# GpSimd's sums of the state products one per scan step, started at the end of the scan; two PSUM copies on ScalarE

**Profiler page.** How to read it: one execution, slowest core, us unless ns; L and a number is a source line. 1 busy time by engine, 2 the same in 40 slices (tenths; PEclk the granted TensorE clock), 3 DMA queues, 4 the chain that set the end, 5 groups by cost and what they waited for, 6 DMA issues and landing times.

```text
span 1124.8 us, 15933 instructions
## 1 busy us (share of the span) xinstructions
PE 1039.5 (92%) x6048; PEld 411.4 (37%) x6048; DVE 760.1 (68%) x1202; ACT 674.9 (60%) x1132; POOL 197.7 (18%) x119
## 2 busy tenths in 40 slices
PE   5799998988999999999999989999989978989998
PEld 2233333335333333333333334443333323334443
DVE  2687326348999999999999521137898999881110
ACT  4687525346078888888888773467476745524331
POOL 0222631006000000000000000002445433440000
PEclk9899999999999999999999999999999999999999
DMA  8000000038940330312000000000000000000000
GB/s 270 1 2 1 1 0 1 0 128 235 299 87 4 64 58 10 65 23 45 8 5 7 8 1 0 1 1 0 1 0 1 0 1 0 1 10 1 10 9 10
DMA packets 31202, 38.37 MB, mean 34 GB/s; under 512 B 7964, under 2 KB 22300, under 8 KB 30744
## 3 DMA queue, kind: packets, MB, share of 16 engines
q1 hardware_dynamic: 31128, 37.37, 13.1%
HBM read 23.23 MB, written 13.86 MB: 33 GB/s over the span
## 4 chain that ended last, share of the span: by engine, by line
PE 48%; DVE 25%; ACT 6%; issue 3%; POOL 1%; DVEq 0%; ACTq 0%; POOLq 0%
PE PS L1510 16%; DVE ffn L926 15%; PE PS L1038 6%; PE PS L1014 4%; DVE PS L1063 2%; PE PS L1495 2%; PE PS L1498 2%; DVE arena L1723 2%; PE PS L1521 2%; ACT arena L1048 2%; PE PS L1577 1%; PE PS L1080 1%; DVE arena L1714 1%; PE PS L916 1%; DVE arena L1732 1%
## 5 line engine op out<-in xcount | busy, mean ns | idle before, releaser
L1048 ACT ACTIVATE arena<-PS 128x384 f32<-128x384 f32 (+1 forms) x512 | 257.8, 547 | 83.2 <-PE PS L1014 71.5
L926 DVE CUSTOM_DVE_ANT_0 ffn<-PS,XP 128x1024 bf16<-128x1024 f32 x256 | 300.7, 1217 | 3.1 <-PE PS L916 3.0
L916 PE MATMUL PS<-arena 48*128 48x512 bf16 (+3 forms) x704 | 172.8, 324 | 5.6 <-DVE MX L926 5.5
L1014 PE MATMUL PS<-arena 50*128 50x512 bf16 (+3 forms) x640 | 168.6, 319 | 1.5 <-ACT arena L1048 1.3
L1038 PE MATMUL PS<-arena 128*32 128x256 f32 x2048 | 162.4, 394 | 1.0
L1540 ACT ACTIVATE arena<-PS,w_scl 128x512 f32<-128x512 f32 x64 | 43.6, 687 | 137.7 <-PE PS L1510 137.5
L1510 PE MATMUL PS<-arena,w_h2T 128*128 128x512 f32 x256 | 116.5, 601 | 0.0
L1510 PE MATMUL PS<-arena,w_h1T 128*128 128x512 f32 x256 | 115.3, 594 | 0.4 <-DVE arena L1549 0.4
L1723 DVE TENSOR_TENSOR_SCAN arena<-arena 128x512 f32<-128x512 f32 x64 | 87.5, 1367 | 0.3
L1014 PEld LDWEIGHTS PS<-arena 50*128 50x128 bf16 x640 | 50.3, 94 | 101.5 <-ACT arena L1048 70.7
L1757 POOL TENSOR_TENSOR arena<-arena 128x512 f32<-128x512 f32 x32 | 56.5, 1766 | 155.0 <-DVE arena L1732 155.0
(11 more groups left out here) (228 smaller groups left out, 1577.3 us busy)
## 6 DMA issues: line engine op xcount, KB each, us to landing
arena<-scr SPq DMA_DIRECT2D x64, 192.0 KB, 5.6
scr<-arena SPq DMA_DIRECT2D x16, 384.0 KB, 5.3
scr<-arena SPq DMA_DIRECT2D x16, 256.0 KB, 4.7
scr<-arena SPq DMA_DIRECT2D x16, 128.0 KB, 3.2
XP<-xT SPq DMA_DIRECT2D x1, 1024.0 KB, 4.9
w_h1T<-h1T SPq DMA_DIRECT2D x1, 1024.0 KB, 6.4
w_h2T<-h2T SPq DMA_DIRECT2D x1, 1024.0 KB, 8.3
arena<-MH SPq DMA_DIRECT2D x64, 4.0 KB, 1.7
```

The source lines that it names most:

```text
L916: mm = t.matmul(PS[:, bank, k0 - lo:k1 - lo], packed(m, g, v, slice(q * P, (q + 1) * P), KP), packed(m, g, 2 + v, slice(k0, k1), KP), star ...
L926: v.tensor_tensor_reduce(JUNK[:, u % 2, :], PS[:, bank:bank + 2, :].rearrange("p a b -> p (a b)"), STRIP[:, at:at + S], 1.0, -3.0e38, ALU. ...
L1014: mm = t.matmul(PS[:, score_bank(T, i), at:at + b_ - a_], packed(n, g, 2 + v, slice(kt * P, (kt + 1) * P), KP + MROWS), packed(n, g, v, sl ...
L1048: nc.scalar.activation(PT[:, T % 2, score_head(T, i), a0_:a1_], PS[:, score_bank(T, i), a0_:a1_], ACT.Exp).then_inc(s_free, 1)
```

**Old kernel.**

| what | value |
|---|---|
| time, median of three runs | 1128.75 us |
| profiled execution, its time / its span | 1126.67 us / 1124.8 us |
| PE, DVE, ACT, POOL busy over the span | 1039.5, 760.1, 674.9, 197.7 us |
| 810 to 850 us: PE, DVE, ACT, POOL busy of 40 | 36.49, 38.73, 23.36, 17.54 us |
| 850 to 890 us: the same | 37.71, 35.55, 26.00, 19.12 us |
| 950 to 1008 us, of 58 | 53.58, 49.35, 29.13, 29.41 us |
| 1008 to 1125 us, of 117 | 112.61, 15.37, 34.80, 0.55 us |

**Computes.**

```python
proj = einsum(layer_norm(u), in_proj_w)          # x, z, dt_raw, res, B, C, sg
xc = silu(conv1d(x) + conv_b)                    # depthwise, 4 taps
dt = softplus(dt_raw); A = -exp(A_log)           # 16 states a channel
def step(hstate, t_in):
    dt_t, B_t, C_t, sg_t, x_t = t_in
    dA = exp(dt_t[..., None] * A)
    hstate = dA * hstate + dt_t[..., None] * B_t[:, None, :] * x_t[..., None]
    y_t = sum(hstate * C_t[:, None, :], axis=-1)
    s_t = mean(hstate * sigmoid(sg_t)[:, None, :], axis=1)
    return (hstate, (y_t, s_t))
y = group_norm(ys + xc * D) * silu(z)
out = einsum(concatenate([y, s_seq]), out_proj_w) + res + u
```

**Change tried.** GpSimd's additions of a step are split up: in place of two or three in a row behind the fourth product of a group, every step has one, and each waits until that step's scan is done (`m_st`). The eight product buffers stay. Three additions of the last group follow the last step. ScalarE takes over two copies out of PSUM, of the raw step size and of B and C in bf16; the softplus then waits for the absolute value alone. The additions of the first layer norm (`carry_pool`) move by some steps.

```diff
@@ m_evict_xdt_act and after it
             nc.scalar.activation(DU[:, chunk(c)], PS[:, m_bank(c, 1), :], ACT.Abs).then_inc(m_abs, 1)
+            nc.scalar.copy(DT[:, chunk(c)], PS[:, m_bank(c, 1), :]).then_inc(m_dt, 1)
+
+        def m_evict_bc_act(a, c):
+            a.wait_ge(m_p, 5 * c + 3)
+            nc.scalar.copy(BCP[:, chunk(c)], PS[:, m_bank(c, 2), :]).then_inc(m_bc, 1)
@@ m_conv_dve
-            v.wait_ge(m_abs, c + 1)
-            v.tensor_copy(DT[:, at], PS[:, m_bank(c, 1), :]).then_inc(m_dt, 1)
@@ m_bc_dve
-            v.wait_ge(m_p, 5 * c + 3)
-            v.tensor_copy(BCP[:, at], bc).then_inc(m_bc, 1)
@@ m_softplus_act
-            a.wait_ge(m_dt, c + 1)
+            a.wait_ge(m_abs, c + 1)
@@ step_pool
+        def behind_scan(g, u):
+            g.wait_ge(m_st, min(u + 1, NU))
+
+        def pair_pool(g, q, i):
+            s = quad_products(q)
+            g.wait_ge(m_hc, 4 * q + 2 * i + 2)
+            nc.gpsimd.tensor_tensor(s[2 * i], s[2 * i], s[2 * i + 1], ALU.add).then_inc(m_pair, 1)
+
+        def quad_pool(g, q):
+            s = quad_products(q)
+            c, k = divmod(q, 4)
+            g.wait_ge(m_pair, 2 * q + 2)
+            if k == 0:
+                if c >= 2:
+                    g.wait_ge(m_y, 2 * (c - 1))
+                nc.gpsimd.tensor_tensor(YA[:, c % 2, :], s[0], s[2], ALU.add).then_inc(m_hp, 1)
+            else:
+                nc.gpsimd.tensor_tensor(s[0], s[0], s[2], ALU.add).then_inc(m_quad, 1)
+
+        def sum_pool(g, q):
+            c, k = divmod(q, 4)
+            if k > 0:
+                y = YA[:, c % 2, :]
+                g.wait_ge(m_quad, 3 * c + k)
+                g.wait_ge(m_hp, q)
+                nc.gpsimd.tensor_tensor(y, y, quad_products(q)[0], ALU.add).then_inc(m_hp, 1)
+
         def step_pool(g, u):
-            q, i = divmod(u, 4)
-            c, k = divmod(q, 4)
-            s = [HC[:, (4 * q + k) % 8, :] for k in range(4)]
-            y = YA[:, c % 2, :]
-            if i in (1, 3):
-                g.wait_ge(m_hc, u + 1)
-                nc.gpsimd.tensor_tensor(s[i - 1], s[i - 1], s[i], ALU.add).then_inc(m_pair, 1)
-            if i == 3:
...
+            behind_scan(g, u)
+            if u % 4 == 3:
+                pair_pool(g, u // 4, 0)
+            elif u % 4 == 0 and u >= 4:
+                pair_pool(g, u // 4 - 1, 1)
+            elif u % 4 == 1 and u >= 5:
+                quad_pool(g, (u - 5) // 4)
+            elif u % 4 == 2 and u >= 6:
+                sum_pool(g, (u - 6) // 4)
@@ late_act, chunk 0 (chunks 1 to 3 alike, ahead of m_evict_sg_act)
             m_evict_xdt_act(a, 0)
+            m_evict_bc_act(a, 0)
             m_evict_sg_act(a, 0)
@@ late_pool: after which step each carry_pool stands
-            carry 1 after step 7, carry 2 after step 25, carry 3 after step 43
+            carry 1 after step 6, carry 2 after step 38, carry 3 after step 54
+            pair_pool(g, 15, 1)
+            quad_pool(g, 15)
+            sum_pool(g, 15)
             group_root_pool(g, 1)
```

More of the change, by code:

```diff
@@ L1747, in collect_dve, with quad_products @@
                                    op0=ALU.add, op1=ALU.mult).then_inc(m_y, 1)
-        def step_pool(g, u):
-            q, i = divmod(u, 4)
-            c, k = divmod(q, 4)
-            s = [HC[:, (4 * q + k) % 8, :] for k in range(4)]
-            y = YA[:, c % 2, :]
-            if i in (1, 3):
-                g.wait_ge(m_hc, u + 1)
-                nc.gpsimd.tensor_tensor(s[i - 1], s[i - 1], s[i], ALU.add).then_inc(m_pair, 1)
-            if i == 3:
[L1759 to L1768, removed]
+        def quad_products(q):
+            return [HC[:, (4 * q + k) % 8, :] for k in range(4)]
@@ L2022, in late_act @@
                 if u == 11:
+                    m_evict_bc_act(a, 1)
                     m_evict_sg_act(a, 1)
@@ L2047, in late_act @@
                 if u == 28:
+                    m_evict_bc_act(a, 2)
                     m_evict_sg_act(a, 2)
@@ L2073, in late_act @@
                 if u == 45:
+                    m_evict_bc_act(a, 3)
                     m_evict_sg_act(a, 3)
@@ L2178, in late_pool @@
             carry_pool(g, 0)
-            for u in range(8):
+            for u in range(7):
                 step_pool(g, u)
             carry_pool(g, 1)
-            for u in range(8, 26):
+            for u in range(7, 37):
+                step_pool(g, u)
+            group_root_pool(g, 0)
+            for u in range(37, 39):
                 step_pool(g, u)
             carry_pool(g, 2)
[L2185 to L2188, removed]
+            for u in range(39, 55):
                 step_pool(g, u)
             carry_pool(g, 3)
-            for u in range(44, NU):
+            for u in range(55, NU):
                 step_pool(g, u)
+            pair_pool(g, 15, 1)
+            quad_pool(g, 15)
+            sum_pool(g, 15)
             group_root_pool(g, 1)
```

**Predicted.** TensorE and VectorE were taken to bound the scan's stretch in turn. VectorE's 13 us back, less 2, leaves 11 us, two thirds reaching the end: 1128.75 - 7.5 = 1121.3 us, between 1114 and 1128.5 us.

**Effect.** Change in run time: -0.65%.

The changed kernel took 1120.29 us (median of seven runs, 1119.04 to 1125.52) against 1128.75 us for the kernel before (seven runs, 1125.37 to 1132.53): ratio 0.9935, 95% interval 0.9913 to 0.9958. Run again later beside the kernel before it had 0.9940, 0.9917 to 0.9963. It is faster by about 0.65%, or 7.3 us by that ratio; the two medians lie 8.5 us apart.

What follows compares the result with a forecast made beforehand.

Steps and rivals of the forecast that it cites:

- VectorE gets some 13 us back: In the scan's stretch: about 6 us from scans, perhaps 3 from convolution and product, 4 at most from copies.
- the net 11 us: VectorE's 13 us back less about 2 us for closer additions; the part in TensorE-bound steps is lost.
- Scans, 6 us forecast before the cost of close following: Over 64 steps, the mean scan of 1.367 us is 0.09 above the free one: about 6 us.
- Convolution and product, 3 us forecast: Product of step size and input averages 1.170 us against 0.69 for copies; four, with the convolution, give perhaps 3 us.
- That the scan behind an addition is held until it ends: A scan starting 0.61 us into a GpSimd addition takes 1.75 us against 1.28, so seems held until the addition ends.
- The close following costs 0.05 to 0.1 us a step, 2 us in all: Where nothing else stands between two scans, the addition holds the next by 0.05 to 0.1 us: about 2 us.
- The copies, up to 4 us of VectorE, landing where ScalarE has idle time: Six copies of 0.69 us leave VectorE, 4 us at most; ScalarE takes them, about 0.6 us each, when idle.
- Two thirds of VectorE's saving reach the end: Of the net 11 us, two thirds counted as reaching the end, 7.5 us; savings in TensorE-bound steps are lost.
- The strongest way to a slower kernel: Scans held 0.15 us or more in nearly all steps (some 10 us), ScalarE's copies delaying softplus and decays: near 1132 us.

Runs made afterwards that it cites:

- the kernel before with thin additions: Kernel before the change, with GpSimd's additions cut to 8 of 512 columns, number and order of instructions kept; ratio 0.9954 (0.9936 to 0.9971).

**Why the prediction was right, and where its terms were off.**

*What was forecast:* VectorE gets some 13 us back, loses 2 to the closer additions, and two thirds of the net 11 us reach the end: 1121.3 us. Measured: 1120.29 us, ratio 0.9935 (0.9913 to 0.9958), 7.3 us faster. Direction and time were right; some of the terms were not, and their errors cancelled.

*The main cause.* The additions' place gives the gain. With the additions alone moved to the end of the scan (both copies left on VectorE) the kernel took 0.9950 of the time before (0.9933 to 0.9967); with the copies alone moved, 0.9992 (0.9973 to 1.0011). In the kernel before, ten of 64 scans took 1.70 to 2.28 us, against 1.21 to 1.28 for a free one. GpSimd made two or three additions in a row behind every fourth product, and four of the ten scans came due while the second or third of them ran. One came due while an addition of the layer norm ran, and five while a pair addition ran that had started behind a product, with nothing of its row ahead of it. Now 54 of 60 additions start 0.08 us after a scan ends, beside two VectorE operations that read one tensor from PSUM, and no scan is over 1.35 us. Cutting the additions of the kernel before to 8 of 512 columns gave 0.9954 (0.9936 to 0.9971), so within these intervals the new place wins all that their contention cost.

*Scans, 6 us forecast before the cost of close following:* low. The 64 scans went from 87.5 to 81.4 us, 6.1 us less, and that is after this cost (1.2 us, below), so 7.3 us before it. The forecast took 1.28 us for a free scan; in half of the chunks a free one takes 1.21 to 1.24 us.

*Convolution and product, 3 us forecast:* low. The convolution's nine taps (its multiply-and-add operations) went from 8.5 to 6.8 us, the four products of step size and input from 4.7 to 2.8, and the convolution's first multiplication from 2.5 to 1.6: 4.5 us. In step 11, where the taps of the second chunk stand, two of the three took 1.64 us each before and 0.75 with the additions alone moved, and the step went from 9.54 to 7.57 us.

*That the scan behind an addition is held until it ends:* right but for the last 0.1 to 0.2 us, and shown from both sides. When an addition began first, the scan was held (1.90 us with the additions started behind the product); when a scan began first, the addition took 2.2 to 2.3 us and the scan its usual 1.27. The Trainium skill, page "SBUF — State Buffer", section "Who interferes with whom", says that a VectorE instruction with two SBUF inputs contends with a GpSimd instruction that reads SBUF, and that issue order decides which of two contending engines waits. These traces agree: for the scan (1.90 us), for the taps of the convolution (1147 ns on average in place of 752, with the copies alone moved) and for an operation of one column (1.25 us in place of 0.16).

*The close following costs 0.05 to 0.1 us a step, 2 us in all:* the price is right, 0.06 us in 21 scans, so 1.2 us. In the time it cannot be seen: the changed kernel with additions of 8 columns took 0.9944 (0.9921 to 0.9968), against 0.9940 (0.9917 to 0.9963) for the changed kernel itself on the same chip; a cost of 2 us would lie within these intervals too.

*The copies, up to 4 us of VectorE, landing where ScalarE has idle time:* they did free VectorE, and hardly moved the end. Alone they gave 0.08%, which is within the interval of nothing; on top of the moved additions 0.10 to 0.15%, which these runs cannot tell from nothing either. The traces show two things that took from them. With the additions in their old place, the freed time went in part to the convolution, whose taps then met the additions more (1147 ns for 950): VectorE's busy time from the first to the last scan fell by 1.8 us, where six copies of 0.69 us left. With the additions moved, VectorE came to the first change of chunk sooner and stood 2.75 us waiting for the softplus, which ScalarE could not start sooner as its activation ahead of it had waited 4.47 us for TensorE. TensorE then waited 3.43 us for VectorE, and ran the next matmuls at the lower clock. Compared with the trace of the additions alone, what the copies bring in the other steps (1.8 us) is nearly lost in this one step (1.7 us). Whether the low clock is due to the copies stays open. It stood at that place in the three traces of the changed kernel (one of them with additions of 8 columns) and in the one with the copies alone moved (0.72 over 6 us). But it also stood there in the kernel before with additions of 8 columns, which leaves the copies on VectorE, and not in the one with the additions behind the product, which has them on ScalarE.

*Two thirds of VectorE's saving reach the end:* too many. VectorE's busy time from the first to the last scan fell by 15.6 us, more than the 11 forecast, and 7.3 came out, about half. (Two thirds of 11 are 7.3 us; the forecast took 7.5.) The larger saving and the smaller share cancelled, so that the time came out so near is in part luck. With the additions alone moved it was about half as well, 5.6 of 11.5 us. For the copies the share is not known, as their 0.9 us (of 1.8 us of busy time, moved alone) is within the interval of nothing.

*The strongest way to a slower kernel* had each scan held by 0.15 us or more and the softplus delayed by ScalarE's copies, and did not come. The scans were held by 0.06 us. VectorE's operation behind the softplus of the second chunk started 52.0 us after the first scan before, and 51.3 us after it in both traces of the changed kernel; VectorE waits for it at that place because it comes sooner. But the gain was less robust than the forecast said. With the additions still one per step and the copies still on ScalarE, but each addition started behind the product, a change of one semaphore, the kernel took 0.9994 of the time before (0.9973 to 1.0015).

**What to carry to other kernels.**

Where GpSimd and VectorE work side by side, look at what VectorE does in the 1.3 us after the event that starts the GpSimd instruction, and tie the start to the event that is nearly always followed by enough VectorE work that was not held here: operations that read one tensor from SBUF and one from PSUM. Work with both inputs in SBUF was held, and so was work with one input from SBUF to SBUF. Spreading the instructions evenly is not enough. Price the contention by cutting the GpSimd instructions to a few columns, which gives an estimate of the most there is to win in one run. Time taken off an engine at a change of stage is worth what the next wait there allows: look at who is due next (here the softplus on ScalarE) before counting it.

**What the runs showed of the hardware that was not expected.**

A VectorE operation of one column with two SBUF inputs, 0.16 us by itself, took 1.25 us behind a GpSimd addition of 512 columns: a held operation costs what is left of the holder, not what it moves. The held scan did not wait for the whole addition: one that started 0.61 us into an addition of 1.27 us took 1.75 us, 0.1 to 0.2 us less than the addition's rest (0.66) and a free scan (1.22 to 1.28) together.

Operations with one input were held too, where they read SBUF and wrote SBUF. A cast of 64x512 f32 to bf16, 0.42 us by itself, took 0.99 us when it started 0.56 us into an addition. The convolution's first multiplication by a scalar, 0.54 us by itself, took 1.10 us in the kernel before, started 0.44 us into an addition, and 1.46 us with the copies alone moved, started 0.09 us into one. VectorE's operations with one tensor from PSUM were not held: the product took 0.67 us beside an addition.

The granted TensorE clock fell to 1.2 GHz behind waits of TensorE in the scan, but the length of the wait does not tell when. At the first change of chunk a wait of 3.43 us was followed by it in all three traces that have it; one of 2.59 us was in the kernel before with thin additions (0.72 over 6 us) and was not with the additions alone moved; one of 2.31 us was with the copies alone moved, and one of 2.41 us was not with the additions behind the product. The eight matmuls behind the wait took 4.64 to 6.06 us in the five traces with the low clock, and 3.60 in the three others; step 16, in which they run, took 4.26 to 5.68 us in the five, and 2.78 to 3.03 in the three.

Two traces of the changed kernel differ by 2.4 us in the scan (226.28 and 223.90 us), a third of the whole gain: 0.9 us at that place and 1.6 us between the scans of steps 33 and 34, where the clock was 0.86 over 6 us in the longer trace and 1.00 in the other. The kernel before had such a stretch too, in its steps 12 and 13 (0.72 over 816 to 822 us), but these took 4.93 and 4.61 us, and 4.93 and 5.21 at a clock of 1.00 with the additions alone moved. What its steps 11 to 16 lost to the latter lies in step 11 (9.54 us for 7.57), in which two taps of the convolution took 1.64 us in place of 0.75 beside GpSimd's additions.
